# Attention scores over all 128 rows with zero-padded queries, and copy pieces issued behind a shared block's weights

### What is the reference?

```python
qkv = x @ Wqkv.T + bqkv                       # x: [4, 4096, 1024]
q, k, v = split(heads(qkv))                   # 16 heads, head size 64
attn = softmax(q @ k.T / 8)
x = layernorm(x + merge(attn @ v) @ Wo.T + bo)

out = (silu(x @ shared_gate.T) * (x @ shared_up.T)) @ shared_down.T
probs = softmax(x @ router_w.T)               # 7 experts, top 2, renormalised
routed = sum(combine[:, e] * swiglu_e(x) for e in range(7))   # inner size 4096
x = layernorm(x + out + routed)
```

### Which lines change?

The queries of a pair go into a buffer of their own per parity, with one plane for each head whose other 64 rows are zero; the score matmul takes all 128 rows of K for each head. VectorE clears these rows at the start, and evicts and squares the queries in two operations of 64 rows. The buffer for even pairs lies where the output weights go, so these are now loaded once the scores of the seventh pair are done. In the shared blocks from the second on, GpSimd waits until the block's down weights have landed before it issues copy pieces.

```diff
@@ -160,6 +160,8 @@
     assert nc.sbuf_base == r0_end
 
     a0 = r0_end
+    nc.sbuf_base = a0
+    q_p0 = al("q_p0", [128, 2, TOK], BF16)
     nc.sbuf_base = a0
     wo_s = al("wo_s", [128, KC, D], BF16)
     b0 = nc.sbuf_base
@@ -216,7 +218,7 @@
     avs = al("avs", [128, 2, QW], F32)
     rcp = al("rcp", [128, QW], F32)
     V_p = al("V_p", [128, 2, KT, 192], BF16)
-    q_p = al("q_p", [128, 2, TOK], BF16)
+    q_p = [q_p0, al("q_p1", [128, 2, TOK], BF16)]
     wqkv_s = al("wqkv_s", [128, 2, 3, KC, 128], BF16)
     es = al("es", [128, ESN, 1024], BF16)
     sq = al("sq", [128, 4, QW], BF16)
@@ -330,9 +332,8 @@
                 if it >= 2:
                     t.wait_ge(exp_done, it - 1)
                 for h2 in range(2):
-                    hs = slice(h2 * 64, h2 * 64 + 64)
-                    t.matmul(ps[it % 2][:, h2 * 512:(h2 + 1) * 512], K_p[hs, hp % 2, kt * 128:(kt + 1) * 128],
-                             q_p[hs, hp % 2, qc * 512:(qc + 1) * 512],
+                    t.matmul(ps[it % 2][:, h2 * 512:(h2 + 1) * 512], K_p[:, hp % 2, kt * 128:(kt + 1) * 128],
+                             q_p[hp % 2][:, h2, qc * 512:(qc + 1) * 512],
                              start=True, stop=True).then_inc(s_done, 1)
             def next_projections():
                 if it < ITER and hp + 1 < PAIRS:
@@ -517,6 +518,9 @@
         v.memset(ones_m[:], 1.0)
         v.memset(ones_f[:], 1.0)
         v.memset(zero_i[:], 0).then_inc(zero_set, 1)
+        for i in range(2):
+            v.memset(q_p[i][64:128, 0, :], 0.0)
+            v.memset(q_p[i][0:64, 1, :], 0.0)
         v.memset(V_p[:, :, :, 64:128], 1.0).then_inc(const_set, 1)
         v.wait_ge(const_set, 1)
         v.wait_ge(const_in, 16 * 3)
@@ -544,14 +548,22 @@
                 v.reduce_max(out=mh_s[:, col:col + 1], in_=bank[:], axis=AX.X).then_inc(proj_copied, 1)
             else:
                 b = KQ.index((kind, c))
-                dst = (K_p if kind == "K" else q_p)[:, hp % 2, c * 512:(c + 1) * 512]
-                bias = (bk_s if kind == "K" else bq_s)[:, hp:hp + 1]
-                v.tensor_scalar(out=dst, in0=bank[:], scalar1=bias, scalar2=None, op0=ALU.add).then_inc(proj_copied, 1)
+                cs = slice(c * 512, (c + 1) * 512)
+                if kind == "K":
+                    dst = [(slice(0, 128), K_p[:, hp % 2, cs])]
+                else:
+                    dst = [(slice(0, 64), q_p[hp % 2][0:64, 0, cs]), (slice(64, 128), q_p[hp % 2][64:128, 1, cs])]
+                bias = bk_s if kind == "K" else bq_s
+                for rows, d in dst:
+                    op = v.tensor_scalar(out=d, in0=bank[rows, :], scalar1=bias[rows, hp:hp + 1], scalar2=None, op0=ALU.add)
+                op.then_inc(proj_copied, 1)
                 v.wait_ge(proj_copied, n + 1)
                 if hp * 12 + b >= 4:
                     m = hp * 12 + b - 4
                     v.wait_ge(proj_done, m // 12 * NG + GROUPS.index(("B", m % 12)) + 1)
-                v.tensor_tensor(out=sq[:, b % 4, :], in0=dst, in1=dst, op=ALU.mult).then_inc(sq_set, 1)
+                for rows, d in dst:
+                    op = v.tensor_tensor(out=sq[rows, b % 4, :], in0=d, in1=d, op=ALU.mult)
+                op.then_inc(sq_set, 1)
 
         def bound(hp):
             v.wait_ge(proj_copied, NG * (hp + 1))
@@ -1012,7 +1024,6 @@
         g.dma_start(out=idbf[:], in_=ident32).then_inc(constb_in, 16)
         g.dma_start(out=upp_s[:], in_=upper).then_inc(constb_in, 16)
         g.dma_start(out=rw_s[:, :, 0:7], in_=rw_t).then_inc(constb_in, 16)
-        g.dma_start(out=wo_s[:].rearrange("p a b -> p (a b)"), in_=wo_t).then_inc(constb_in, 16)
         for hp in range(2, PAIRS):
             g.wait_ge(proj_done, NG * (hp - 1))
             g.dma_start(out=wqkv_s[:, hp % 2], in_=wqkv_t[:, hp, :, :, :]).then_inc(wqkv_in[hp % 2], 16)
@@ -1020,6 +1031,8 @@
         g.wait_ge(proj_done, NG * PAIRS)
         for i in range(NT):
             g.dma_start(out=acc[:, i, :], in_=xq[i * 128:(i + 1) * 128, :]).then_inc(res_in, 16)
+        g.wait_ge(s_done, 2 * QCN * KT * (PAIRS - 1))
+        g.dma_start(out=wo_s[:].rearrange("p a b -> p (a b)"), in_=wo_t).then_inc(constb_in, 16)
         convert(6 * CONV_A, CONV_B)
         g.wait_ge(bob_in, 16)
         for i in range(NT):
@@ -1044,6 +1057,8 @@
             if fq == 0:
                 g.wait_ge(attn_set, 2 * PAIRS * QCN)
             g.dma_start(out=wd[par][:], in_=sdt[:, 4 * fq:4 * fq + 4, :]).then_inc(wd_in[par], 16)
+            if fq >= 1:
+                g.wait_ge(wd_in[par], 16 * (fq // 2 + 1))
             convert(CONV_B + fq * (n_conv - CONV_B) // FA, CONV_B + (fq + 1) * (n_conv - CONV_B) // FA)
             if fq == 1:
                 g.wait_ge(zero_set, 2)
```

### Where does the old version spend its time?

One profiled execution on the slowest core, in us unless ns is written; L12 is line 12 of the kernel. 1 busy time (PEld: TensorE's weight loads), 2 busy tenths in 40 slices (PEclk: granted clock), 3 DMA queues, 4 the chain that ended last, 5 costly groups with the idle time before them and its releaser, 6 DMA issues.

```text
span 3965.6 us, 65520 instructions; the slowest of 8 cores (3923.6 to 3965.6 us)
## 1 busy us (share of the span) xinstructions
PE 3812.2 (96%) x25026; PEld 2176.7 (55%) x25026; DVE 1238.5 (31%) x1829; ACT 1476.1 (37%) x1681; POOL 569.3 (14%) x634
## 2 busy tenths in 40 slices
PE   6999999999998897899999999999999999999997
PEld 3333333333322443344677777777777777777743
DVE  3444444344336642333211111111111111111166
ACT  2999999999997310011011111111111111111113
POOL 1000000000014021000221221122222122211130
PEclk9999999999999998999999999999999999999998
DMA  9999999997078868984889889798797987987872
GB/s 160 110 113 113 111 112 112 111 112 86 1 138 106 155 76 102 121 112 101 230 296 279 298 258 302 261 281 294 267 296 259 276 296 268 288 284 255 256 222 85
DMA packets 105866, 753.91 MB, mean 190 GB/s; under 512 B 19120, under 2 KB 39632, under 8 KB 59600
## 3 DMA queue, kind: packets, MB, share of 16 engines
q0 software_dynamic: 89744, 705.11, 79.9%
q1 hardware_dynamic: 15824, 44.62, 3.1%
HBM read 1069.78 MB, written 183.02 MB: 316 GB/s over the span
## 4 chain that ended last, share of the span: by engine, by line
PE 80%; DMA 8%; ACT 4%; issue 2%; another core or an unknown queue 2%; DVE 2%; POOL 1%; ACTq 0%; DVEq 0%; SPq 0%; POOLq 0%
PE pb L502 28%; PE pb L480 14%; PE ps L334 7%; PE pb L353 7%; PE pb L357 5%; PE pb L442 4%; PE pb L415 4%; PE pb L316 4%; PE pb L420 4%; ACT es L897 3%; DMA ring<-wbf,widx 3%; PE pb L312 3%; DMA xT<-xt_in 1%; DMA slot_d<-zero_i 1%
## 5 line engine op out<-in xcount | busy, mean ns | idle before, releaser
L502 PE MATMUL pb<-xgT,ring 128*128 128x256 bf16 x11264 | 1287.0, 273 | 8.3 <-DMA ring<-wbf,widx 4.8
L502 PEld LDWEIGHTS pb<-xgT,ring 128*128 128x128 bf16 x11264 | 1100.6, 98 | 207.4 <-issue 11.7
L897 ACT ACTIVATE es<-ps,nm_s 128x1024 bf16<-128x1024 f32 x1024 | 1092.3, 1123 | 91.7 <-PE ps L334 83.5
L952 ACT ACTIVATE s1r<-pb 128x512 bf16<-128x512 f32 x352 | 210.1, 597 | 1584.5 <-PE pb L502 1584.5
L837 DVE TENSOR_TENSOR hr<-s1r,pb 128x512 bf16<-128x512 bf16 x352 | 242.1, 688 | 1525.8 <-PE pb L502 1525.8
L480 PE MATMUL pb<-ring,hr 128*128 128x512 bf16 x2816 | 665.1, 379 | 0.0
L1098 POOL DMA_INDIRECT ring<-wbf,widx x286 | 270.0, 944 | 1252.5 <-PE pb L480 1142.5
L334 PE MATMUL ps<-q_p,K_p 64*128 64x512 bf16 x2048 | 400.6, 386 | 21.4 <-ACT es L897 5.9
L480 PEld LDWEIGHTS pb<-ring,hr 128*128 128x128 bf16 x2816 | 275.5, 98 | 257.3
L353 PE MATMUL pb<-es,V_p 128*128 128x512 bf16 x1024 | 399.3, 390 | 2.7 <-ACT es L897 2.6
L357 PE MATMUL pb<-es,V_p 128*128 128x512 bf16 x1024 | 388.6, 379 | 2.2 <-DVE avs L575 2.2
(11 more groups left out here) (153 smaller groups left out, 1865.6 us busy)
## 6 DMA issues: line engine op xcount, KB each, us to landing
wbf<-wtab POOLq DMA_DIRECT2D x91, 1536.0 KB, 42.7
ybuf<-ystage SPq DMA_DIRECT2D x44, 512.0 KB, 5.7
xT<-xt_in POOLq DMA_DIRECT2D x8, 1024.0 KB, 36.6
acc<-xq POOLq DMA_DIRECT2D x16, 512.0 KB, 13.7
wg<-sgt POOLq DMA_DIRECT2D x8, 1024.0 KB, 19.3
wu<-sut POOLq DMA_DIRECT2D x8, 1024.0 KB, 34.6
wd<-sdt POOLq DMA_DIRECT2D x8, 1024.0 KB, 42.8
out<-outb SPq DMA_DIRECT2D x16, 512.0 KB, 2.7
```

Source lines behind the costliest of these rows:

```text
L502: mm = t.matmul(pb[2 * part + s % 2][:, fb * 256:(fb + 1) * 256], ring[ring_slot(k)][:, w0:w0 + 128], xgT[:, tl % 2, kc, :], start=(kc == ...
L897: s.activation(out=es[:, it % ESN, :], in_=ps[it % 2][:], func=AF.Exp, scale=0.125, bias=nm_s[:, hp % 2:hp % 2 + 1]).then_inc(exp_done, 1)
```

### How long did it take before?

| what | value |
|---|---|
| time, median of three (lowest, highest) | 3963.71 us (3959.78, 3969.65) |
| the profiled execution: its time, its span on the slowest core | 3967.18 us, 3965.6 us |
| spans of the eight cores | 3923.6 to 3965.6 us |
| TensorE busy | 3812.2 us, 96% |
| ScalarE, VectorE, GpSimd busy | 37%, 31%, 14% |
| VectorE busy from 400 to 700 us | 131.0 of 300 us |
| TensorE's wait for shared up weights, 1300 to 1960 us | 46.8 us |
| DMA engines' busy share, 1390 to 1470 / 1800 to 1840 / 1840 to 1880 us | 0.74 / 0.43 / 0.27 |
| shared weights and behind them three pieces, from issue to the next piece that is let through | 1504.8 to 1558.2 us |
| last piece issued, first routed weights issued | 1812.2 us, 1835.8 us |

### Did it help?

Run time went up by 0.61%.

The kernel became slower. They give a ratio of 1.0061 with a 95% interval of 1.0048 to 1.0073, about 24 us more, and lie from 3985.4 to 3995.9 us, outside the predicted range of 3934 to 3968.

What follows compares the result with a forecast made beforehand. The prediction took TensorE to bound attention through the first seven pairs, busy 297 of 300 us. From 3963.7 us it added 4 for the scores and took off 20 for the shared blocks: 3948 us, range 3934 to 3968.

Steps and rivals of the forecast that it cites:

- The stream of the padded scores (+4 us): Attention, first seven pairs: four full-array matmuls take 0.864 us per step against 0.86 before, +4 us in all.
- the way to slower: Attention scores: if padding keeps the gap ahead, each step grows 0.11 us, kernel about 4043 us; chance one in ten.
- Over 7 x 128 steps that is +4 us: Attention: the padded step's growth on TensorE, summed over 128 steps in each of seven pairs, gives +4 us.
- The added half-height evictions and the clearing fall on VectorE, which is 44% busy, and cost nothing: Attention, VectorE: moving queries out in halves and clearing the zero rows was to add no time.
- The later load of the output weights meets idle queues: Late attention: loading the output weights after the seventh pair's scores was to find idle queues; no time was added for it.
- The shared blocks (-20 us): Shared stage: copy pieces behind the weights save 5, 11 and 2 us of three waits, 2 of slow matmuls; -20 us.
- the first wait: Shared stage: TensorE's first of three waits for weights, 28.8 us, was to shrink by 5 us.

### Why was the prediction wrong?

The kernel got slower by a ratio of 1.0061 (1.0048 to 1.0073) because attention grew by 21 us on every core and the gap behind it by 6 to 11 us on all but one, while the gain in the shared blocks reached only cores that didn't set the time. The main cause is the scores and what came with them: with the copy pieces in their old order the kernel took 3994.2 us, as much as with both parts.

- **The stream of the padded scores (+4 us): right.** The prediction said that the half-array pair had already paid its saving in the gaps around it, 0.32 us behind and some 0.1 us ahead, so that four full-array matmuls of 0.216 us take as long. A step without projections is 0.86 us before and after, and most other steps grew by 3 or 4 ns. The Trainium skill, "TensorEngine Tiling (Array Packing)", section "Key Properties", says that changing the tiling mode drains TensorE; by that rule the half-array pair pays at both ends, and the trace agrees, with the weight load for V held 0.23 us there and not held between full-array matmuls. The growth of 0.11 us in each step, to 4043 us, that the prediction named as the way to slower didn't come.
- **"Over 7 x 128 steps that is +4 us": this step failed.** It summed TensorE's stream over a stage of pairs of heads, 128 steps each, in which TensorE, with the padded scores, waits for ScalarE at eleven steps of each pair (five of them before). There the time from the start of the two score matmuls to their end counts, and not their share of the stream: the two half-array matmuls end together 0.39 us behind the start, the two full ones 0.59 us, so the exponential starts 0.18 us later (0.75 us behind the scores instead of 0.57), and the scores two steps on wait for it. These eleven steps grew by 65 to 172 ns, 1.2 us per pair. With the half-array matmuls put back, none of them grew, and attention was 11 us shorter.
- **"The added half-height evictions and the clearing fall on VectorE, which is 44% busy, and cost nothing": this step failed.** The queries of a pair are now moved out of PSUM in two operations of 64 rows, and one of these takes as long as one of 128 (0.76 us). Once in each pair such an eviction stands ahead of the two copies at the change of query chunk, when TensorE has two banks to go on with. That step of the pair went from 2.1 to 3.4 us. With half-array matmuls but evictions in halves, attention was 10.3 us longer than before. A mean busy share doesn't tell whether a wait ends on the engine.
- **"The later load of the output weights meets idle queues": this step failed.** The load itself is in time, landing some 100 us ahead of its use. But three copy pieces of routed weights are issued right behind it, with the DMA engines' busy share at 1.03 from 1148 to 1200 us, and the first of them landed 13 us later than before. They are the first of eight, which wait for one another; behind these, in GpSimd's program, come 16 additions of the output bias, 37 us in a row, which began 35.6 us later and so ran past the end of attention. On all cores but one they held an operation of VectorE to their end, and TensorE waited for it 6 to 11 us. Without the additions the gap was 2.2 us on all cores, and the ratio 1.0036 (1.0015 to 1.0058) instead of 1.0061. The Trainium skill, "SBUF — State Buffer", section "SBUF: two separate sides", has VectorE and GpSimd lock one pair of ports for a whole instruction, with the loser blocked; an operation of VectorE with two inputs in SBUF is one of those concerned. The trace agrees that VectorE is held, but not always for one instruction: on core 0 two operations of 0.69 us took 2.7 us each, so each was held for less than one addition of 2.3 us, and TensorE didn't wait; on the seven others 0.69 us of work took 29 to 35 us, up to the end of the whole row of additions.
- **The shared blocks (-20 us): right on a core by itself, wrong for the time.** GpSimd issues 32 scatters there, which write the token numbers into the slot list. On the four cores where these did no harm, the shared stage took 507 to 517 us, against 523 to 556 us on the four such cores before, more than forecast. The term that was too small is the first wait, for the weights of block 2, of which the prediction took off 5 us: it was 22 to 38 us on three of these cores before, and 3 to 14 us on the four after. But during the scatters TensorE loses 25 to 41 us on four of eight cores or more, in all six kernels with scatters. In the changed kernel such a core has its weights for block 2 by the time it goes on, and the order gains it next to nothing: 529 to 548 us, and 537 to 547 us on the stopped cores before. In the profiled executions, a core that waited for weights came last before, and one that was stopped after. With nothing but the wait ahead of the copy pieces added to the kernel before, the ratio was 0.9984 (0.9967 to 1.0001).

How the scatters stop the other engines, and why on some cores and not on others, stays open. That the stop comes with them is shown: with the 32 scatters left out the shared stage took 501.4 to 502.2 us on all eight cores.

### What carries over to other kernels?

Where two engines hand work to each other through two buffers, sum the time from input to hand-over at the steps where the other engine is the limit, and not the stream alone: a step can keep its length and still lengthen the pair. When a load is moved in an in-order queue, look at what stands behind it that is not a load, here elementwise work that held another engine for up to 35 us. And a gain has to be checked on the core that sets the time: here a wait taken away on half the cores left the stop on the others.

### What was not expected of the hardware?

- GpSimd's additions of 128x1024 f32 shut out a VectorE operation with two SBUF inputs for 20.5 us before and 34.2 us after on the slowest cores, across many of GpSimd's instructions in a row, although two copies and eight reciprocals of VectorE (the reciprocals 6.80 us in all, from 1230.5 us in the kernel before) ran at their usual length inside the same row of additions. On core 0 of the kernel after, the same operation was let in after 2 us, between two additions.
- A VectorE eviction of 64x512 takes 0.76 us and one of 128x512 takes 0.75 us; the squares take 0.43 us either way.
- While one core's GpSimd issued 32 scatters of 128 tokens in 41 us, its VectorE started work 36 us and its ScalarE 9 us late; cores 4 to 7 showed nothing of the kind. TensorE's granted clock was 0.80 on average in the stretch with the stop, and 48 matmuls right behind a wait of 11 us took 13.2 instead of 10.5 us, nearly all of the first 6 us at 1.2 GHz (granted clock 0.51).
